# A graph kernel: the nodes without edges beside the scalar scores in one stage, its stores on ScalarE, the look-ups in the first layer, and a scalar sum weighted on ScalarE

### Which function is being tuned?

```python
edge_index = jnp.stack([src, dst])
x = _layernorm(x + _L0_gnn_ref(x, ..., edge_index, 16))      # mean over edges of an MLP on (x_i, x_j - x_i)
x = _layernorm(x + _L1_gnn_ref(x, ..., edge_attr_3, edge_index))  # 8-head attention, + bias
x = _layernorm(x + _L2_gnn_ref(x, ..., src, dst))            # attention with one scalar score per edge
x = _layernorm(x + _L3_gnn_ref(x, edge_index, ...))          # GCN convolution with loops, then linear
...
# L2: h = x @ Wv + bv; e = q[src] + k[dst]; attn = softmax over the edges of a node
#     out = segment_sum(h[src] * attn[:, None], dst)
```

### Which lines change?

The large `untouched_nodes` stage is moved from its place behind `edge_mlp` to that of `scalar_scores`, and both run in one stage: each engine does one step of the one and one step of the other in turn. All stores of that stage are issued by ScalarE, and the ring of sources of `scalar_scores` grows from 7 to 14 tiles. The look-ups move to `edge_mlp`: GpSimd writes the map there two tiles a step in the first 98 steps and looks up two tiles a step from step 100 on, and the sum `res` (target row plus bias) moves from GpSimd to VectorE. In `scalar_sum` the weight of the edges is multiplied into the rows by ScalarE (`xw`) and no longer into the selection matrix by VectorE, and the small operations of the normalization are done for seven tiles at once.

```diff
+LOOK = 100
...
+Side = namedtuple("Side", "step lag")
+Beside = namedtuple("Beside", "sync pool act dve end")
+
+
+def run_beside(step, lag, unroll, units, other):
+
+    for j in range(max(units + lag, TILES + other.lag if other else 0)):
+        if j < units + lag:
+            step(j // unroll, j % unroll)
+        if other and j < TILES + other.lag:
+            other.step(j // UNROLL, j % UNROLL)
...
         edge_mlp(nc, d, m)
-        untouched_nodes(nc, d, m, out, P, 0, 2, PLAIN_COLS // 2, 3 * BATCH, BATCH, GROUP)
         untouched_nodes(nc, d, m, out, TAIL, P * PLAIN_COLS, 1, 1, 1, 1, 1)
         gat_scores(nc, d, m)
         gat_softmax(nc, m)
         gat_sum(nc, d, m)
-        scalar_scores(nc, d, m)
+        untouched_nodes(nc, d, m, out, P, 0, 2, PLAIN_COLS // 2, 3 * BATCH, BATCH, GROUP, scalar_scores)
         scalar_softmax(nc, m)
         scalar_sum(nc, d, m)
         gcn(nc, d, m, out)
...
+                def look_up(i):
+
+                    if i == 0:
+                        hold(pool, s.map_out, 16 * TILES)
+                    pool.indirect_dma_start(m.idx_l1[:, i, 0:1], None, m.node_map,
+                                            bass.IndirectOffsetOnAxis(ap=m.idx_l0[:, i, 0:1], axis=0)).then_inc(s.found, 16)
...
-                        pool.indirect_dma_start(m.node_map,
-                                                bass.IndirectOffsetOnAxis(ap=col(m.map_idx, k.t), axis=0),
-                                                col(m.edge_id, k.t), None,
-                                                bounds_check=NODES - 1, oob_is_err=False)\
-                            .then_inc(s.map_out[k.slot], 16)
-                    if k := at(g, u, 1):
-
-                        hold(pool, s.dst_in[k.slot], 16 * (k.turn + 1))
-                        hold(pool, s.y_done, k.t - (2 * RING - 1))
-                        pool.tensor_tensor(res[:, k.half, k.slot, :], xd[:, k.slot, :], m.b2[:], ALU.add).then_inc(s.res_done, 1)
+                        for i in range(2 * k.t, min(2 * k.t + 2, TILES)):
+                            pool.indirect_dma_start(m.node_map, bass.IndirectOffsetOnAxis(ap=col(m.map_idx, i), axis=0),
+                                                    col(m.edge_id, i), None, bounds_check=NODES - 1, oob_is_err=False)\
+                                .then_inc(s.map_out, 16)
+                        for i in range(2 * (k.t - LOOK), 2 * (k.t - LOOK) + 2):
+                            if 0 <= i < TILES:
+                                look_up(i)
...
-                run_steps(pool, step, 1, LONG)
-                for slot in range(RING):
-                    pool.wait_ge(s.map_out[slot], 16 * (TILES // RING))
+                run_steps(pool, step, 0, LONG)
+                for i in range(2 * (TILES - LOOK), TILES):
+                    look_up(i)
...
+                    if k := at(g, u, 1):
+
+                        dve.wait_ge(s.dst_in[k.slot], 16 * (k.turn + 1))
+                        wait(dve, s.y_done, k.t - (2 * RING - 1))
+                        dve.tensor_tensor(res[:, k.half, k.slot, :], xd[:, k.slot, :], m.b2[:], ALU.add).then_inc(s.res_done, 1)
...
-def untouched_nodes(nc, d, m, out, n, first, width, units, unroll, batch, group):
+def untouched_nodes(nc, d, m, out, n, first, width, units, unroll, batch, group, start=None):
...
+        beside = start(nc, m, ctx) if start else Beside(None, None, None, None, lambda sp: None)
...
-                    if k := group_end(g, u, ROWS_LAG):
-                        number, slot, _ = group_of(g, u, ROWS_LAG)
-                        hold(sp, s.rows_done, (k.t + 1) * width)
-                        lo = k.body_slot - (group - 1)
-                        sp.dma_start(piece_ap(out_at, k.t - (group - 1)), y[:, lo:lo + group, :, :].rearrange("p k w f -> p (k w f)"))\
-                          .then_inc(s.out_done[slot], 16)
-                steps(sp, step, ROWS_LAG)
+                steps(sp, step, 0, beside.sync and beside.sync(sp))
+                beside.end(sp)
...
-                    if main and inside:
-                        look_up(g * unroll + u)
-                steps(pool, step, 5)
-                if main:
-                    pool.wait_ge(s.found, 16 * units)
-                else:
-                    look_up(TILES - 1)
-                    pool.wait_ge(s.found, 16)
+                steps(pool, step, 5, beside.pool and beside.pool(pool))
...
-                steps(act, step, ROWS_LAG)
+                    if k := group_end(g, u, ROWS_LAG + 1):
+                        number, slot, _ = group_of(g, u, ROWS_LAG + 1)
+                        hold(act, s.rows_done, (k.t + 1) * width)
+                        lo = k.body_slot - (group - 1)
+                        act.dma_start(piece_ap(out_at, k.t - (group - 1)), y[:, lo:lo + group, :, :].rearrange("p k w f -> p (k w f)"))\
+                          .then_inc(s.out_done[slot], 16)
+                steps(act, step, ROWS_LAG + 1, beside.act and beside.act(act))
...
-                steps(dve, step, NORM + 1)
+                steps(dve, step, NORM + 1, beside.dve and beside.dve(dve))
...
-def scalar_scores(nc, d, m):
...
+def scalar_scores(nc, m, ctx):
+
+    own, s = phase(nc, "scalar_scores", ["scaled", "x2_done", "q_done"], ["x2_out"], [(n, UNROLL) for n in ("x_in", "src_in")])
+    ctx.enter_context(own)
+
+    def sb(name, shape, dt=F32):
+        return ctx.enter_context(nc.sbuf_tensor("ss_" + name, shape, dt))
+    xs, x2 = sb("xs", [P, UNROLL, FEAT]), sb("x2", [P, RING, FEAT])
+    ax, junk = sb("ax", [P, 2, FEAT]), sb("junk", [P, 2, FEAT])
+    alpha, beta, gamma = (m.affine[:, 0, j, :] for j in range(3))
+
+    def sync(sp):
+        def step(g, u):
+            if k := tile_at(g, u, 0):
+                hold(sp, s.scaled, k.t - (UNROLL - 1))
+                sp.dma_start(xs[:, k.body_slot, :], tile_rows(m.x_src, k.t)).then_inc(s.x_in[k.body_slot], 16)
+        return Side(step, 0)
+
+    def end(sp):
+        for slot in range(RING):
+            sp.wait_ge(s.x2_out[slot], 16 * (TILES // RING))
+
+    def pool(eng):
+        def step(g, u):
+            if k := tile_at(g, u, 2):
+                hold(eng, s.x_in[k.body_slot], 16 * (k.body + 1))
+                gather_pos(eng, m, s, k, xs[:, k.body_slot, :], m.state[2], m.idx_l1[:, k.t, 0:1], s.src_in[k.body_slot])
+        return Side(step, 2)
+
+    def act(eng):
+        def step(g, u):
+            if k := tile_at(g, u, 6):
+                eng.wait_ge(s.src_in[k.body_slot], 16 * (k.body + 1))
+                wait(eng, s.x2_done, k.t - 1)
+                eng.activation(ax[:, k.pair, :], xs[:, k.body_slot, :], ACT.Identity, bias=col(gamma, k.t),
+                               scale=col(alpha, k.t)).then_inc(s.scaled, 1)
+            if k := tile_at(g, u, 9):
+                hold(eng, s.x2_done, k.t + 1)
+                eng.dma_start(tile_rows(m.x2_src, k.t), x2[:, k.slot, :]).then_inc(s.x2_out[k.slot], 16)
+        return Side(step, 9)
+
+    def dve(eng):
+        def step(g, u):
+            if k := tile_at(g, u, 7):
+                wait(eng, s.x2_out[k.slot], 16 * k.turn)
+                eng.wait_ge(s.scaled, k.t + 1)
+                eng.scalar_tensor_tensor(x2[:, k.slot, :], m.bias[:], col(beta, k.t), ax[:, k.pair, :],
+                                         ALU.mult, ALU.add).then_inc(s.x2_done, 1)
+                wait(eng, s.q_done, k.t - 1)
+                eng.wait_ge(s.x2_done, k.t + 1)
+                eng.scalar_tensor_tensor(junk[:, k.pair, :], x2[:, k.slot, :], 1.0, m.q_row[:], ALU.mult, ALU.mult,
+                                         accum_out=col(m.q_src, k.t)).then_inc(s.q_done, 1)
+        return Side(step, 7)
+    return Beside(sync, pool, act, dve, end)
...
 def scalar_sum(nc, d, m):
...
+        xw = sb("xw", [P, 2, FEAT])
+        aggT, y, rows = sb("aggT", [P, 2, FC, P]), sb("y", [P, 2, RING, FEAT]), sb("rows", [P, RING, FEAT])
...
-        v = norm_space(sb)
+        v = group_space(sb)
...
-                        norm_rows(act, s, v, rows[:, k.slot, :], y[:, k.slot, :], k)
-                    if k := tile_at(g, u, 10):
-                        norm_root(act, m, s, v, k)
-                run_steps(act, step, 14)
+                        group_rows(act, s, v, rows[:, k.slot, :], y[:, k.half, k.slot, :], k)
+                    if (k := tile_at(g, u, 11)) and k.slot == RING - 1:
+                        group_root(act, m, s, v, k)
+                    if k := tile_at(g, u, 4):
+                        act.wait_ge(s.x_in[k.slot], 16 * (k.turn + 1))
+                        wait(act, s.agg_done, k.t - 1)
+                        act.activation(xw[:, k.pair, :], xs[:, k.slot, :], ACT.Copy, scale=col(m.attn2, k.t)).then_inc(s.weighted, 1)
+                run_steps(act, step, 21)
...
-                        pe.wait_ge(s.x_in[k.slot], 16 * (k.turn + 1))
+                        pe.wait_ge(s.weighted, k.t + 1)
                         pe.wait_ge(s.sel_done, k.t + 1)
```

(89 more changed lines are left out.)

### What did one profiled run look like?

One profiled execution on the slowest core, in us unless ns is written; L12 is line 12 of the kernel. 1 busy time (PEld: TensorE's weight loads), 2 busy tenths in 40 slices (PEclk: granted clock), 3 DMA queues, 4 the chain that ended last, 5 costly groups with the idle time before them and its releaser, 6 DMA issues. The chain is left out here.

```text
span 4035.7 us, 84849 instructions
## 1 busy us (share of the span) xinstructions
PE 3108.9 (77%) x20061; PEld 2706.7 (67%) x20061; DVE 3260.7 (81%) x12506; ACT 2104.4 (52%) x4932; POOL 2434.7 (60%) x2973
## 2 busy tenths in 40 slices
PE   2899999999788888779999459990006888677776
PEld 1899999999667777557777347770005666566665
DVE  4577788888677777578888889996668999888887
ACT  0344444444357777657777326664434666544444
POOL 1788788888365665377777113336762333477776
PEclk7999999999889999889999779995558999899999
DMA  1576655544345444355555148876767888777775
GB/s 55 96 120 121 123 122 123 123 123 123 92 153 183 181 179 177 145 152 167 170 170 166 48 138 253 254 241 201 228 185 212 272 265 270 235 212 220 228 232 175
DMA packets 566731, 699.58 MB, mean 173 GB/s; under 512 B 95170, under 2 KB 508570, under 8 KB 556252
## 3 DMA queue, kind: packets, MB, share of 16 engines
q1 hardware_dynamic: 431196, 519.83, 41.9%
q0 software_dynamic: 78592, 122.93, 14.1%
q10 hardware_dynamic: 56448, 51.41, 3.7%
HBM read 493.70 MB, written 257.72 MB: 186 GB/s over the span
## 5 line engine op out<-in xcount | busy, mean ns | idle before, releaser
L847 PE MATMUL bank<-mlp_x_high,w 128*128 128x256 f32 x1568 | 439.1, 280 | 0.0
L848 PE MATMUL bank<-mlp_x_low,w 128*128 128x256 f32 x1568 | 438.8, 280 | 0.0
L849 PE MATMUL bank<-mlp_x_high,w 128*128 128x256 f32 x1568 | 438.5, 280 | 0.0
L908 ACT CAST mlp_x_high<-bank 128x512 fp32r<-128x512 f32 x196 | 115.4, 589 | 574.3 <-PE bank L860 574.3
L1279 PE MATMUL bank<-w_res,main_xT 128*128 128x256 f32 x1560 | 404.4, 390 | 0.0
L1904 POOL TENSOR_TENSOR sc_res<-sc_rows,bl_all 128x256 f32<-128x256 f32 x196 | 150.7, 769 | 329.4 <-ACT sc_rows L668 329.4
L1725 POOL TENSOR_TENSOR gc_msg<-gc_h,score 128x256 f32<-128x256 f32 x196 | 121.2, 618 | 358.2 <-PE bank L1766 229.5
L2042 PE MATMUL bank<-w_gcn,gn_aggT 128*128 128x256 f32 x784 | 227.6, 415 | 111.2 <-DVE gn_y L2079 110.8
L1279 PEld LDWEIGHTS bank<-w_res,main_xT 128*128 128x128 f32 x1560 | 274.4, 196 | 47.7 <-issue 2.4
L847 PEld LDWEIGHTS bank<-mlp_x_high,w 128*128 128x128 f32 x1568 | 295.2, 188 | 0.0
L849 PEld LDWEIGHTS bank<-mlp_x_high,w 128*128 128x128 f32 x1568 | 294.6, 188 | 0.0
(11 more groups left out here) (460 smaller groups left out, 11835.9 us busy)
## 6 DMA issues: line engine op xcount, KB each, us to landing
main_xin<-x SPq DMA_DIRECT2D x39, 1280.0 KB
out<-main_y SPq DMA_DIRECT2D x39, 1280.0 KB
x_src<-mlp_xs SPq DMA_DIRECT2D x196, 128.0 KB
state<-mlp_rows SPq DMA_DIRECT2D x196, 128.0 KB
gs_xs<-x_src SPq DMA_DIRECT2D x196, 128.0 KB
h_src<-gs_h SPq DMA_DIRECT2D x196, 128.0 KB
gc_h<-h_src SPq DMA_DIRECT2D x196, 128.0 KB
gc_own<-state SPq DMA_DIRECT2D x196, 128.0 KB, 3.2
```

The source lines that it names most:

```text
L847: pe.matmul(out_ap, high, x_high[:, q, c, :], start=c == 0, stop=False)
L848: pe.matmul(out_ap, high, x_low[:, q, c, :], start=False, stop=False)
L849: ins = pe.matmul(out_ap, low, x_high[:, q, c, :], start=False, stop=c == 2 * FC - 1)
```

### How long did it take before?

| | |
|---|---|
| time, median of 3 runs | 4034.43 us (4033.83 to 4039.66) |
| the profiled execution: time, span of the trace | 4037.59 us, 4035.7 us |
| busy, share of the span: TensorE / VectorE / ScalarE / GpSimd | 77% / 81% / 52% / 60% |
| mean DMA rate over the span | 173 GB/s |

### What was expected?

VectorE and ScalarE were to bound the merged stage, GpSimd `edge_mlp`, with a DMA floor under `scalar_sum`: 4034 - 200 + 45 - 40, a few us less for the tail, gives 3835 us; likeliest 3830, range 3765 to 3895 us.

### Did it help?

Change in run time: -6.0%.

The changed kernel takes 3793.8 us (median of 4 runs, 3785.1 to 3800.7) where the kernel before takes 4034.1 us (median of 4 runs): a ratio of 0.940 (95% interval 0.939 to 0.941), 240 us less. The span of its trace is 3783.4 us, 252.3 us shorter than the one before.

What follows compares the result with a forecast made beforehand.

Steps and rivals of the forecast that it cites:

- 665 us for the merged stage: Large `untouched_nodes` with `scalar_scores`: VectorE and ScalarE near 600 us each, with filling and draining, give about 665 us.
- its rival: Merged stage: engines held in program order overlap nothing, 866 us again, whole time about 4055 us; chance of slower 0.02.
- the 200 us that the forecast expected: Merged stage: saving from about 665 us in place of the 866 us that the two stages took.
- the queue: Large `untouched_nodes`: SyncE issues loads only behind earlier units' stores, so VectorE waits 129 us; moving stores lets loads run ahead.
- VectorE and ScalarE both near 600 us in program order: Merged stage: summed work of 611 us on VectorE and 541 on ScalarE, plus store issues, sets its length.
- 50 us for issuing them: Merged stage: ScalarE's 235 added store issues cost an estimated 50 us.
- GpSimd becomes the limit of the edge MLP, 45 us lost: `edge_mlp`: with a fourth indirect transfer GpSimd becomes the limit, about 0.25 us a tile, 45 us lost.
- The forecast's two prices: `edge_mlp`, GpSimd per tile: losing `res` saves 0.99 us, a fourth indirect transfer adds 1.34 us.
- 397 us for the scalar sum, 40 us saved: `scalar_sum`: VectorE, busy for 433 of 437 us, loses weighting and most small operations; 397 us expected, 40 us saved.
- a floor of 371 us: `scalar_sum`: DMA at 0.85 of 437 us can't go below 371 us.
- a few us for the tail: Whole kernel: a few us less for the tail, besides the three main terms.

### Why was the prediction right?

**Main cause: two stages of 589 and 277 us became one of 646 us, because their engines' work adds up to less than their times (611 us on VectorE, the most of any engine, for 866 us) and because the loads no longer stand behind the stores.** The forecast gave 665 us for the merged stage; its rival, in which the two stages overlap nothing and take 866 us again, did not come. Neither reason alone gives the 200 us that the forecast expected. Time of the parts concerned, from the last rows of the edge MLP to the first attention rows plus from the last attention rows to the first rows of the scalar sum:

| | large stores issued by SyncE | by ScalarE |
|---|---|---|
| two stages | 643.8 + 317.5 = 961.3 us | 585.7 + 316.7 = 902.4 us |
| one stage | 50.5 + 801.5 = 852.0 us | 50.4 + 685.4 = 735.8 us |

Running together alone gives 109 us, moving the stores alone 59 us, both 225.5 us. (With the move into one stage went three smaller edits that no run separates from it: the look-ups left for the edge MLP, the ring of sources doubled, and the small stores of the score rows moved to ScalarE.) The forecast named the queue (a load stood behind a store that waited for normalized rows) as the reason why VectorE sat 129 us waiting for tiles; with the stores issued by ScalarE and nothing else changed that wait fell to 14.5 us and the time to 3974.8 us. With the stores put back on SyncE in the merged stage VectorE waited 126 us for tiles again and the time was 3916.2 us for 3793.8. The order of the queue is worth twice as much in the merged stage as alone (116 us for 58). VectorE's wait for tiles fell by about as much in both, 118 and 114 us; but in the separate stage VectorE's waits for ScalarE rose from 25 to 80 us in its place, and in the merged stage they stayed under 10 us.

**"VectorE and ScalarE both near 600 us in program order" held for the size, and VectorE alone would not have explained it.** VectorE was busy for 594 of 646 us and waited 8 us for tiles; ScalarE was busy for 515. But with the 196 products for the scalar scores left out, 66 us of its busy time in 600 us of the stage, the stretch from the last attention rows to the first rows of the scalar sum fell by 16 us, to 669.4. From there, without 182 loads of 128 KB of edge rows, it fell by another 18 us, or without ScalarE's 117 us of scaling by another 28 us (one run each). No single bound was found. What the forecast left out is ScalarE's wait of 72 us for its own stores to land; it counted only 50 us for issuing them. Issued one step earlier a store took as long to land, about 10 us, and ScalarE still waited 64 us; the time didn't change. What limits the stage behind VectorE stays open: ScalarE's work, the transfers, or the engines' waits for each other in program order.

**"GpSimd becomes the limit of the edge MLP, 45 us lost" was right: 47.6 us.** GpSimd's gathers followed each other every 5.16 us a tile ((1100.3 - 94.4) / 195) for 4.88 before, 0.28 us more where 0.25 was forecast. (The forecast's two prices, a transfer for 1.34 us more and a sum for 0.99 us less, gave 0.35; it doesn't say what it took off.) That GpSimd sets the pace is shown by a run with the sum of target row and bias put back on it: 5.64 us a tile between row sums for 5.00, and 123 us on the whole. That the size came out is in part luck. In the same run the sum costs GpSimd 0.62 us net, not 0.99: it takes 0.76 us and stands in place of a gap of 0.30 us between two transfers. A transfer of 1.30 us, gap included, in place of such a sum is 0.68 us a tile more, and that is the way from the 4.48 us that GpSimd's step took at the start of the layer before the change (gathers at 103.28 and 107.76 us) to the 5.16 us after it. Only 0.28 us were lost because the step before had become longer further on, 4.91 us in the middle of the layer (gathers at 600.84 and 605.75 us): the sum took 0.92 us there for 0.75, and the gather behind it 1.25 us for 0.98. The price read too high and this slower step cancelled.

**"397 us for the scalar sum, 40 us saved" was the term that was mis-sized: 373 us, and 67 us between the first rows of the sum and of the GCN.** The forecast took a DMA share of 0.85 of 437 us as a floor of 371 us and stayed 26 us above it. The trace after shows a DMA share (the mean busy share of the 16 DMA engines) of 0.96 over the stage and VectorE busy for 353 of 373 us: the stage went down to that floor, so the floor was right and the 26 us above it were not. By their records the selection took VectorE 57 us for 133 (290 ns for 680), and the small operations of the normalization, one set for seven tiles, 45 us for 92 (records of one engine overlap, so these savings are more than the 79 us of busy time that it lost). These two parts of the edit weren't separated by a run.

**The sum:** the forecast's terms are -200 + 45 - 40 = -195 us, and a few us for the tail; measured are -225.5 + 47.6 - 67.1 = -245 us in the profiled execution, which at 3785.1 us was 9 us below the median. 3830 us was forecast and 3793.8 us measured: the merge gave 25 us and the scalar sum 27 us more than forecast, and the edge MLP cost 3 us more.

### What carries over to other kernels?

Add the busy times of two stages engine by engine before merging them: the merged stage here came to within 6% of the largest sum (646 us for VectorE's 611), and taking work from that one engine then gave little (16 us of stage time for 66 us of work), since it then waited for another engine. Look at what each DMA issue stands behind in its issuer's program; a load behind a store that waits for results at the end of the pipeline made VectorE and TensorE wait here, at a price of 60 us in the separate stage and 122 us in the merged one. And where an engine issues indirect transfers, count them by their pace, gaps included, and check whether its other work fills those gaps before pricing it.

The Trainium skill (DMA: Bandwidth & Descriptors, Issuing engines are not separate DMA queues) says that issuing from several engines saves only the time to initiate a transfer. This case's runs show a larger effect of another kind: 60 us in the separate stage and 122 us in the merged one, from the waits that stand ahead of a load in the same issuer's program.

### What did the runs show of the hardware?

VectorE's operations in the edge MLP got faster with the change, though none of them was edited. Groups by line, before and after:

```profile
L951 DVE TENSOR_TENSOR mlp_h_low<-mlp_h,mlp_h_high 128x512 fp32r<-128x512 f32 x196 | 209.0, 1066 | 6.7
...
L949 DVE CAST mlp_h_high<-mlp_h 128x512 fp32r<-128x512 f32 x196 | 144.0, 735 | 12.9 <-ACT mlp_h L916 4.9
```

```profile
L975 DVE TENSOR_TENSOR mlp_h_low<-mlp_h,mlp_h_high 128x512 fp32r<-128x512 f32 x196 | 138.1, 704 | 6.7
...
L973 DVE CAST mlp_h_high<-mlp_h 128x512 fp32r<-128x512 f32 x196 | 88.7, 452 | 4.4 <-ACT mlp_h L935 4.4
```

The subtraction went from 1066 to 704 ns and the cast from 735 to 452 ns. The Trainium skill (GPSIMD Engine Reference, 1. Specifications) states that GpSimd shares its SBUF interfaces with VectorE, with contention for VectorE instructions in a 2-port perf mode or with two SBUF inputs. The traces agree for the subtraction, which has two inputs in SBUF, and show the same for the cast, which has one: the change took GpSimd's 128x256 sum out of the layer, and the operations were slow where that sum ran at the same time. The cast, the subtraction and the sum before the change, then the subtraction and the sum with the sum put back on GpSimd in the changed kernel (start us, us):

```profile
604.04 0.96 DVE L949 CAST mlp_h_high<-mlp_h 128x512 fp32r<-128x512 f32 x1
605.04 1.10 DVE L951 TENSOR_TENSOR mlp_h_low<-mlp_h,mlp_h_high 128x512 fp32r<-128x512 f32 x1
604.67 0.92 POOL L794 TENSOR_TENSOR mlp_res<-mlp_xd,b_all 128x256 f32<-128x256 f32 x1
```

```profile
605.47 0.75 DVE L973 TENSOR_TENSOR mlp_h_low<-mlp_h,mlp_h_high 128x512 fp32r<-128x512 f32 x1
603.27 0.76 POOL L815 TENSOR_TENSOR mlp_res<-mlp_xd,b_all 128x256 f32<-128x256 f32 x1
```

Before the change, between 200 and 1050 us, the subtraction ran beside the sum in 149 of 176 tiles and took 1.16 us there on average, 0.70 us in the other 27. The cast took 0.97 us beside it and 0.45 us otherwise; the sum itself 0.94 us beside one of the two and 0.76 us otherwise. With the sum back on GpSimd the subtraction met it in only 10 of 150 tiles: 1.22 us there, 0.71 us in the others. So the mean of 748 ns in that run (503 ns for the cast) is no sign against the sum as the cause: the two mostly miss each other there. VectorE's gain didn't shorten the layer, whose pace GpSimd sets after the change.
